# Routed rows by way of DRAM, six last experts in three fp32r passes, zeros in one wait, and a product moved

## What was changed

Rounds 0 to 7 no longer go through `back`: VectorE copies BY to SBUF, a transfer writes the 128 rows to a DRAM table, and at the end of round 7 GpSimd gathers five blocks of rows from that table by an index of row to place (rows that belong to no such round point to a row of zeros). VectorE adds the gathered rows to X. Rounds 8 and up keep `back`. The load of the attention's Wkv1 is issued after the gather's rows are used, since GT lies where it goes. In the last mixture, experts 2 to 7 of `up2` run as three fp32r passes, with the splits of weights and rows made by ScalarE (high), GpSimd and VectorE (low). Fifteen products of zeros are issued ahead of the second graph attention's gathering, and one of the eight-column products `logits2` moves between two experts.

```diff
             def back(r, last=False):
-                pe.wait_ge(pt_ready, r + 1)
-                for y, ready in ((yh, yh_ready), (yl, yl_ready)):
-                    pe.wait_ge(ready, r + 1)
+                pe.wait_ge(pt_ready, r - 7)
+                for y, ready, n in ((yh, yh_ready, r - 7), (yl, yl_ready, r + 1)):
+                    pe.wait_ge(ready, n)
...
                 down(e)
-                if e:
-                    back(e - 1)
...
+            keep_on("on3", 15, 2)
...
             logits2(2)
-            logits2(3)
...
             for e in range(2):
                 slot(psum.take(("up", e), "dve", slot=1 + e))
                 up2(e, [(0, 500)])
+                if e == 0:
+                    logits2(3)
...
             for e in range(2, 8):
                 slot(u)
-                up2(e, WIDE).then_inc(u.sem, 1)
+                if e < SPLIT2:
+                    up2(e, WIDE).then_inc(u.sem, 1)
+                else:
+                    pe.wait_ge(xt2_pad, 2)
+                    pe.wait_ge(xt2_lo, 4)
+                    pe.wait_ge(ew1_lo, e - SPLIT2 + 1)
+                    xs = [(XT2h[:, k, :], XT2l[:, k, :]) if k < 3 else (XT2h3, XT2l3) for k in range(4)]
+                    thrice(u, [(EW1h[e][:, k, :], EW1l[:, k, e, :], *xs[k]) for k in range(4)])
...
+            def from_dram():
+                for c in range(NT):
+                    dv.wait_ge(d_back, 16 * NT)
+                    ve.scalar_tensor_tensor(out=X[0:P, c, :], in0=GT[:, c, :], scalar=sc[0:P, 2, c:c + 1],
+                                            in1=X[0:P, c, :], op0=ALU.mult, op1=ALU.add).then_inc(x_gath, 1)
...
             for e in range(8):
-                sel_turned(e, 1024.0 * e)
-                low(e)
+                if e > 3:
+                    dv.wait_ge(d_rows[e % 4], 16 * (e // 4))
+                dv.wait_ge(by_full, e + 1)
+                ve.tensor_copy(ybuf[e % 4], BY).then_inc(yl_ready, 1)
                 if e == 0:
                     further()
+                    rows_in_dram()
...
+            def rows_low(n, a, b):
+                dv.wait_ge(xt2_hi, n)
+                ve.tensor_tensor(XT2l[:, :, a:b], XT2[:, 0:3, a:b], f32(XT2h[:, :, a:b]), ALU.subtract).then_inc(xt2_lo, 1)
+                ve.tensor_tensor(XT2l3[:, a:b], XT2[:, 3, a:b], f32(XT2h3[:, a:b]), ALU.subtract).then_inc(xt2_lo, 1)
+            rows_low(2, 0, 500)
             softmax8(full("logits2"), 2)
...
+            def weights_high():
+                ac.wait_ge(d_ew1, 64)
+                for e in range(SPLIT2, 8):
+                    copy(EW1h[e][:, :, :], EW1[:, :, e, :]).then_inc(ew1_hi, 1)
...
+            for c in range(NT):
+                ge.indirect_dma_start(GT[:, c, :], None, y_dram[:, :],
+                                      bass.IndirectOffsetOnAxis(ap=gidx[0:P, c:c + 1], axis=0)).then_inc(d_back, 16)
...
+            for e in range(SPLIT2, 8):
+                po.wait_ge(ew1_hi, e - SPLIT2 + 1)
+                ge.tensor_tensor(EW1l[:, :, e, :], EW1[:, :, e, :], f32(EW1h[e][:, :, :]), ALU.subtract).then_inc(ew1_lo, 1)
...
+                sp.wait_ge(yl_ready, r + 1)
+                ye.dma_start(y_dram[128 * r:128 * r + 128, :], ybuf[r % 4]).then_inc(d_rows[r % 4], 16)
```

More of the change, by code:

```diff
@@ L170, in build @@
         iz = sb("iz", [1, 1], I32)
+        gidx = sb("gidx", [128, NT], U32)
+        gint, gnum = sb("gint", [128, 2, NT], I32), sb("gnum", [128, 4, NT])
+        y_dram = nc.dram_tensor("y_dram", (1025, 512), F32, kind="Internal").ap()
         arena = (nc.sbuf_base + 63) // 64 * 64
@@ L275, in build @@
         d_wh = [sem("d_wh%d" % i) for i in range(4)]
-        d_out = sem("d_out")
+        d_out, d_zero, d_back = sem("d_out"), sem("d_zero"), sem("d_back")
+        d_rows = [sem("d_rows%d" % q) for q in range(4)]
+        gidx_ready, x_gath = sem("gidx_ready"), sem("x_gath")
         pool_const, pool_mix, pool_c, pool_xl, pool_xs, pool_wl = (
@@ L298, in build @@
         gl_ready, gate_ready = sem("gl_ready"), sem("gate_ready")
+        ew1_hi, ew1_lo, xt2_pad, xt2_hi, xt2_lo = (sem(n) for n in ("ew1_hi", "ew1_lo", "xt2_pad", "xt2_hi", "xt2_lo"))
         pool_x, nm_ready, brh_ready, br_ready = (sem(n) for n in ("pool_x", "nm_ready", "brh_ready", "br_ready"))
@@ L332, in build @@
         yh, yl = ([fr("y%s%d" % (x, q), oZ + 1024 * q + 512 * i, 512) for q in range(2)] for i, x in enumerate("hl"))
+        ybuf = [ar(29776 + 512 * q, 512) for q in range(4)]
+        GT = ar(35920, NT, 512, p=P)
         krow = ar(oZ + 2560, N)
@@ L366, in build @@
         XT2 = ar(oBV, 4, N)
+        SPLIT2 = 2
+        EW1h = {e: fr("EW1h%d" % e, 29776 + 512 * (e - 2) if e < 6 else 40016 + 512 * (e - 6), 4, 128) for e in range(SPLIT2, 8)}
+        EW1l = fr("EW1l", oRING, 4, 8, 128)
+        XT2h, XT2l = (fr("XT2%s" % x, o, 3, NP) for x, o in (("h", 46144), ("l", 19792)))
+        XT2h3, XT2l3 = (fr("XT2%s3" % x, o, NP) for x, o in (("h", 41040), ("l", 17944)))
         dsc = ar(oTM + 2500, NT, P, p=P)
@@ L751, in more @@
                     te.sem_inc(by_full, left)
-                    back(r - 1, True)
+                    if i:
+                        back(r - 1, True)
+                    else:
+                        for c in range(NT):
+                            te.matmul(PS[0:P, 512 * c:512 * c + 512], zer[0:P, 0:P], zer[0:P, :], start=False, stop=False,
+                                      skip_group_check=True).then_inc(rows_done, 1)
                     for _ in range(11):
@@ L758, in more @@
                     up(r, te.value_load(imore[0:1, 1, i:i + 1], min_val=0, max_val=N))
-                    back(r - 1)
+                    if i:
+                        back(r - 1)
                     down(r)
@@ L1572, in sel_turned @@
             def sel_turned(r, base):
-                if r > 1:
-                    dv.wait_ge(back_done, r - 1)
+                if r > 9:
+                    dv.wait_ge(back_done, r - 9)
                 ve.tensor_scalar(PTx[r % 2][:, :], krow, base, pcol[:, 0:1], ALU.subtract, ALU.is_equal).then_inc(pt_ready, 1)
             def low(r):
-                dv.wait_ge(yh_ready, r + 1)
+                dv.wait_ge(yh_ready, r - 7)
                 ve.tensor_tensor(yl[r % 2][:, :], BY, f32(yh[r % 2][:, :]), ALU.subtract).then_inc(yl_ready, 1)
             flag = ctx.enter_context(ve.register("more_dve"))
+            def from_dram():
[3 more added lines that the diff above has]
+                                            in1=X[0:P, c, :], op0=ALU.mult, op1=ALU.add).then_inc(x_gath, 1)
             def more(i):
@@ L1586, in more @@
                 with ve.If_lt(flag, 1):
-                    ve.wait_ge(pt_ready, r)
+                    if i == 0:
+                        had = dict(dv.have)
+                        from_dram()
+                        dv.have = had
+                    if i:
+                        ve.wait_ge(pt_ready, i)
                     ve.sem_inc(pt_ready, left)
@@ L1597, in more, with rows_in_dram @@
                     dv.have = had
+            def rows_in_dram():
+                i, e = gint[0:P, 0, :], gint[0:P, 1, :]
+                ef, place, first, q = (gnum[0:P, k, :] for k in range(4))
+                k = key[0:P, :]
+                t = step(ve.tensor_copy(i, k))
+                dv.wait_ge(*t)
+                t = step(ve.tensor_scalar(e, i, 10, None, ALU.arith_shift_right))
+                dv.wait_ge(*t)
+                t = step(ve.tensor_copy(ef, e))
+                dv.wait_ge(*t)
+                ve.scalar_tensor_tensor(out=q, in0=ef, scalar=-896.0, in1=k, op0=ALU.mult, op1=ALU.add)
+                t = step(ve.scalar_tensor_tensor(out=place, in0=ef, scalar=-1024.0, in1=k, op0=ALU.mult, op1=ALU.add))
+                dv.wait_ge(*t)
+                t = step(ve.tensor_scalar(first, place, 128.0, None, ALU.is_lt))
+                dv.wait_ge(*t)
+                t = step(ve.scalar_tensor_tensor(out=q, in0=q, scalar=1024.0, in1=first, op0=ALU.subtract, op1=ALU.mult))
+                dv.wait_ge(*t)
+                ve.tensor_scalar(gidx[0:P, :], q, 1024.0, None, ALU.add).then_inc(gidx_ready, 1)
             for e in range(8):
-                sel_turned(e, 1024.0 * e)
-                low(e)
+                if e > 3:
+                    dv.wait_ge(d_rows[e % 4], 16 * (e // 4))
+                dv.wait_ge(by_full, e + 1)
+                ve.tensor_copy(ybuf[e % 4], BY).then_inc(yl_ready, 1)
                 if e == 0:
                     further()
+                    rows_in_dram()
+            dv.wait_ge(*top)
             more(0)
-            dv.wait_ge(*top)
             for c in range(NT):
+                dv.wait_ge(x_gath, c + 1)
                 dv.wait_ge(rows_done, c + 1)
@@ L1817, in _ @@
             bias_low(eb2r[32:40, :], eb2[32:40, :], 4, 2.0)
+            rows_low(4, 500, N)
             for j in range(2):
@@ L1825, in hidden @@
                 i = full(("up", e))
```

(66 more changed lines are left out.)

## The program it belongs to

```python
def _L0_ffn_ref(x, Wr, br, W1, b1, W2, b2):       # top 1 of 8 experts, W1[e], W2[e]: 512 x 512
    xt = x.reshape(-1, h)
    probs = jax.nn.softmax(xt @ Wr + br, axis=-1)
    G = jnp.max(probs, axis=-1)
    idx = jnp.argmax(probs, axis=-1)
    h1 = jax.nn.relu(jnp.einsum('nh,ehf->nef', xt, W1) + b1)
    eo = jnp.einsum('nef,efh->neh', h1, W2) + b2
    Eout = jnp.take_along_axis(eo, idx[:, None, None], axis=1)[:, 0, :]
    y = G[:, None] * Eout
...
def _L1_ffn_ref(x, Wg, W1, b1, W2, b2):           # top 2 of 8 experts, W1[e]: 512 x 128
    probs = jax.nn.softmax(jnp.einsum('btd,de->bte', x, Wg), axis=-1)
    top_p, _top_i = jax.lax.top_k(probs, K)
    top_p = top_p / jnp.sum(top_p, axis=-1, keepdims=True)
    for i in range(K):
        w_in = x * top_p[..., i:i + 1]
        h = jax.nn.gelu(jnp.einsum('btd,edf->ebtf', w_in, W1) + b1[:, None, None, :], approximate=False)
        out = out + jnp.einsum('ebtf,efd->btd', h, W2) + b2_sum
```

## Where the time went without the edit

| what | value |
|---|---|
| time, median of 3 | 1030.66 us (1029.73 to 1030.75) |
| the profiled execution's own time | 1029.13 us |
| its span | 1027.3 us |
| TensorE busy | 964.6 us (94%) |
| VectorE, ScalarE, GpSimd busy | 550.4, 399.3, 92.2 us |
| ten `back` rounds, first and last product | 490.8 and 566.5 us |
| a round's ReLU on ScalarE (four pieces) | 1.14 us |
| `up2` of the last six experts | from 965.2 us, 26.13 us, 96 products |
| one 1 MB part of an expert, issue to landing | 7.6 us |

### Its profile

One profiled execution on the slowest core, in us unless ns is written; L12 is line 12 of the kernel. 1 busy time (PEld: TensorE's weight loads), 2 busy tenths in 40 slices (PEclk: granted clock), 3 DMA queues, 4 the chain that ended last, 5 costly groups with the idle time before them and its releaser, 6 DMA issues. The chain is left out here.

```text
span 1027.3 us, 12415 instructions
## 1 busy us (share of the span) xinstructions
PE 964.6 (94%) x4741; PEld 618.0 (60%) x4741; DVE 550.4 (54%) x1167; ACT 399.3 (39%) x668; POOL 92.2 (9%) x83
## 2 busy tenths in 40 slices
PE   4889888899999999999999899989999899999998
PEld 1345443285454494478776555989997644545665
DVE  6688887632247511442211772498777533657561
ACT  4568676221102210111221342368875553422340
POOL 0000000000020203100000000133431000022000
PEclk9899999899999999999999999999999899999999
DMA  9898979750000102063771200412102100220001
GB/s 323 330 369 328 313 305 374 280 211 1 1 20 1 51 10 75 0 225 110 247 299 41 88 1 10 161 42 82 42 2 92 73 1 3 85 82 1 1 1 50
DMA packets 50761, 121.48 MB, mean 118 GB/s; under 512 B 4482, under 2 KB 18564, under 8 KB 50686
## 3 DMA queue, kind: packets, MB, share of 16 engines
q1 hardware_dynamic: 50158, 119.36, 32.0%
q10 hardware_dynamic: 528, 1.05, 0.3%
HBM read 119.12 MB, written 1.28 MB: 117 GB/s over the span
## 5 line engine op out<-in xcount | busy, mean ns | idle before, releaser
L390 PE MATMUL PS<-AR 128*125 128x512 f32 (+9 forms) x1490 | 420.8, 439 | 6.8 <-issue 1.9
L390 PEld LDWEIGHTS PS<-AR 128*128 128x128 f32 (+3 forms) x1490 | 226.2, 192 | 176.8 <-issue 170.5
L423 PE MATMUL PS<-AR 128*32 128x512 f32 x576 | 89.7, 644 | 27.4 <-DMA AR<-in_basis 22.4
L1866 ACT ACTIVATE AR<-PS 128x500 f32<-128x500 f32 (+6 forms) x73 | 41.8, 577 | 168.9 <-PE PS L390 81.1
L1869 ACT ACTIVATE AR<-iota,AR 125x625 f16<-125x625 f16 x119 | 86.2, 811 | 34.1 <-PE PS L476 34.0
L423 PEld LDWEIGHTS PS<-AR 128*32 128x32 f32 x576 | 20.1, 114 | 84.3 <-issue 48.7
L1246 DVE TENSOR_SCALAR AR<-iota,AR 125x625 f16<-125x625 f16 x165 | 60.5, 444 | 17.6 <-PE PS L476 17.6
L474 PE MATMUL PS<-AR 125*125 125x512 f16 (+9 forms) x425 | 61.5, 302 | 3.2 <-issue 2.8
L474 PEld LDWEIGHTS PS<-AR 125*125 125x125 f16 x425 | 46.2, 142 | 21.7 <-issue 12.1
L2340 POOL TENSOR_TENSOR whl<-AR,whh 128x512 fp32r<-128x512 f32 x32 | 47.3, 1498 | 90.3 <-ACT whh L1866 90.3
L1727 DVE TENSOR_TENSOR HMl<-AR,HMh 128x626 fp32r<-128x626 f32 x64 | 50.6, 830 | 4.3 <-ACT HMh L1866 4.3
(11 more groups left out here) (292 smaller groups left out, 1445.3 us busy)
## 6 DMA issues: line engine op xcount, KB each, us to landing
AR<-in_basis SPq DMA_DIRECT2D x80, 768.0 KB, 7.9
AR<-in_L_ffn_W SPq DMA_DIRECT2D x20, 1024.0 KB, 7.5
AR<-in_L_gnn_Wh SPq DMA_DIRECT2D x8, 512.0 KB, 3.9
AR<-in_L_gnn_Wh SPq DMA_DIRECT2D x16, 256.0 KB, 4.4
AR<-in_L_mix_W_qkv SPq DMA_DIRECT2D x1, 3072.0 KB, 11.5
AR<-in_L_gnn_root SPq DMA_DIRECT2D x2, 1024.0 KB, 15.0
AR<-in_WkvT SPq DMA_DIRECT2D x1, 2048.0 KB, 12.0
AR<-in_L_gnn_W SPq DMA_DIRECT2D x1, 2048.0 KB, 8.5
```

The source lines that it names most:

```text
L390: ins = te.matmul(o, l, r, start=start and i == 0, stop=stop and i == len(pairs) - 1)
L423: ins = te.matmul(CB[32 * j:32 * j + 32, :], Am[:, l, m, 16 * (n % 2):16 * (n % 2) + 32], ring[:, at // 3, at % 3, :], start=m == quarter[ ...
L1866: return se.activation(o, i, ACT.Copy, scale=scale)
```

## Measured

Faster: a run takes 1.4% less time than it did.

The changed kernel takes 1016.07 us (median of 4, 1012.93 to 1019.86) against 1030.7 us (4 runs): ratio 0.9858, 95% interval 0.9829 to 0.9886. It is faster, by 14.6 us instead of the 21.7 us that were forecast, and just outside the forecast range (1003 to 1016). Profiled was an execution of 1015.51 us with a span of 1013.7 us.

A forecast was written before the change was run, and what follows sets the result against it. The prediction took TensorE to bound the kernel in both places where the change acts. It summed 1030.7 - 20 - 2 = 1008.7 and predicted 1009 us, 1003 to 1016 us in 8 of 10 cases.

The forecast's parts named there:

- the term for the rounds: First expert layer: taking ten products out of rounds 0 to 7 saves 21.6 us, 1.5 us given back, net 20 us.
- The other term: Last six experts 0.5 us, low clock stretches 0.9 and 1.6 us, against a softmax about 1 us later: together some 2 us.
- A way back: First expert layer: the ten products putting a round's rows back in order fill 2.7 us of TensorE (490.76 to 493.49).
- the ReLU of round 8: Between the products of round 8 nothing covers ScalarE's 1.14 us step any more: about 1.5 us given back.
- Writes and gather cost nothing: Row writes and the gather from DRAM should end while TensorE does rounds 8 and 9, so they cost nothing.
- The way to slower that I named: 252 GB/s as ceiling keeps rounds at 9.4 us, open gather costs ten: 1039 us; slower by over 0.2% had 0.04.
- TensorE's 5 us: Last six experts: 24 short products each save TensorE some 5 us, but VectorE's 3.88 us chain leaves about 0.5 us.
- GpSimd beside VectorE: Last mixture: GpSimd's subtractions beside VectorE's layer norm and the new splits may put the softmax off by about 1 us.
- The zeros and the moved product: Two stretches with clock 0.82 and 0.84: about 0.9 and 1.6 us to win back by zeros and parting the eight-column products.

## Looking back

### Why the prediction was wrong in size and right in direction

**The main cause of the measured outcome** is the way back that left TensorE in rounds 0 to 7. With the rows by way of DRAM alone the kernel took 1014.8 us, 0.9843 of the kernel before (0.9801 to 0.9884); with everything else alone it took 1030.3 us, 1.0003 (0.9976 to 1.0029). The stretch of the rounds went from 98.6 to 84.0 us, 14.6 us. The other stages about cancel: between the two profiles, the part ahead of the rounds lost 2.8 us, the part after them 0.7 us and the end 0.9 us, and the stretch before the last transposes won 3.4 us, which with the 14.6 us makes the 13.6 us between the two spans. That the two medians also lie 14.6 us apart, to the tenth, is chance, as the runs of one kernel spread over 7 us.

**The step that failed is the term for the rounds: 21.6 us saved, 1.5 us given back, net 20.** It measured 14.6, and that is 5.4 us of the 7.1 us by which the forecast was off (21.7 against 14.6). The saving was taken too large and what was given back too small. The other term, 2 us for the last mixture and the two low stretches of the clock, is the rest: everything but the rows, tried alone, showed no gain (1.0003).

- *A way back does not cost 2.7 us.* I took the time from the start of its first product to the start of the next round's first product. Products overlap in the records, and the fp32 products ahead were still running when that first start was recorded (until 500.66 us by the records, with the start at 500.09). From one round to the next it is 9.33 us before and 7.01 us after, so 2.3 us for ten products, and 8 x 2.3 = 18.5 us. The difference of two whole periods is free of that error.
- *More than the ReLU lost its cover.* I gave back 1.5 us for the ReLU of round 8, and that was right: TensorE's recorded wait was 1.23 us, and from start to start that round took 8.47 us (530.09 to 538.56) instead of 7.01, 1.46 us more. Two other waits I put at nothing. The output products of round 7 now follow those of round 6 directly and wait 0.94 us for VectorE to empty their bank; and the last way back waits 2.03 us instead of 0.78, because VectorE adds the gathered rows before it makes that round's matrix. The three recorded waits together give back 3.4 us (1.23 + 0.94 + 1.25); 18.5 - 3.4 = 15.1, within 0.5 us of the 14.6 measured. About 0.2 us of that half microsecond is the difference between 1.46 and 1.23; if the other new wait costs as much beyond its record, which is an estimate, little is left.

**"Writes and gather cost nothing" was nearly right.** Writing and reading back end 1.2 us too late: with the gather reading rows that lay ready, the rounds, counted from their first bias product, were 1.2 to 1.3 us shorter (78.8 us against 80.0 and 80.1), and the wait was 0.78 us again. The way to slower that I named, with a gather left open and a round held at 9.4 us by weights at a ceiling of 252 GB/s, did not occur: a round took 7.01 us, 332 GB/s were moved and TensorE waited for no weight.

**The three passes: right that TensorE's 5 us would not show, wrong that 0.5 us would remain.** Three fp32r passes instead of plain fp32 in the last six experts end TensorE's work on the last experts sooner (21.0 us from 950.94 to 971.94, against 26.1 us), but VectorE's chain of 3.88 us an expert delivers the low parts of the split hidden values, which the next products need, no sooner. TensorE waited 0.8 and 2.9 us for them, and ran at half clock after it. With plain fp32 instead, the stretch from the last transposes to the end took 71.1 us, with the passes 73.2 (two further profiles of either kind, with the clock low once more ahead of these products, took 72.2 and 72.3 us against 74.7 and 75.3). With the passes and the products put in an order that fills the waits it took 68.3 us and the clock stayed at 1.00; the whole kernel took 1011.3 us, which its runs do not yet tell apart from the changed kernel's 1016.1. So it was the order of the products behind the passes, not the passes, that cost the gain. The granted clock after the wait fits one of its two levels, 1.2 GHz: a product every 0.43 us for those that else take 0.23 us. The Trainium skill (TensorE: Matmul & The Clock Gate, Part 1) says that the throttled clock is the default and that activity releases it; the trace agrees, with 0.83 in the window behind that wait and 1.00 where the wait was filled. Not every low stretch here follows a wait: in the profile before the clock was 0.84 from 940 to 950 us, with TensorE recorded busy throughout.

**GpSimd beside VectorE: forecast to put the softmax off by 1 us, and it did.** VectorE's timeline of the kernel before, that of the changed kernel, and GpSimd's there:

```profile
946.69 0.69 DVE L1182 SCALAR_TENSOR_TENSOR AR<-AR 125x512 f32<-125x512 f32 x1
947.41 0.69 DVE L1798 TENSOR_TENSOR X<-X,AR 125x512 f32<-125x512 f32 x1
```

```profile
933.86 1.65 DVE L1212 SCALAR_TENSOR_TENSOR AR<-AR 125x512 f32<-125x512 f32 x1
935.54 1.65 DVE L1866 TENSOR_TENSOR X<-X,AR 125x512 f32<-125x512 f32 x1
```

```profile
933.34 10.32 POOL L2455 TENSOR_TENSOR EW1l<-AR,EW1h 128x512 fp32r<-128x512 f32 x6 [7.66 <-ACT EW1h L1944]
```

While GpSimd subtracts, operations of VectorE that take 0.69 us in the profile before take 1.65 us; in the kernel without the three passes, where GpSimd has nothing to subtract then, they take 0.69 us again. The softmax of the last mixture starts 3.58 us after the last transposes (944.13 - 940.55) instead of 2.35 us (957.36 - 955.01, and 942.97 - 940.62 without the three passes): 1.2 us, where 1 us was forecast. Half of it reached the end of the chain: VectorE's first low part came 15.6 us after those transposes in the changed kernel and 14.5 us in the kernel without the three passes, its last one 41.2 and 40.6 us after them. The Trainium skill (SBUF — State Buffer, "Who interferes with whom") says that VectorE and GpSimd share a pair of ports, and that a VectorE operation with two inputs in SBUF contends with a GpSimd operation that reads SBUF; the trace agrees, 1.65 us against 0.69.

**The zeros and the moved product: no time is shown for them, though the clock did rise.** In the profile before, two stretches had a clock of 0.82 and 0.84, and I counted 2.5 us for them. In the first, ahead of the second attention's gathering, the clock was 1.00 in all five profiles with the fifteen zeros, and low in both without them (0.82 from 805 to 810 us before; 0.89 from 785 to 800 us in the kernel with the rows alone, where TensorE was busy for only 10.5 of the 15 us). The time did not follow: from the last head's first layer to the last transposes the kernel before took 177.0 us and the changed kernel 173.6, but the kernel with the rows alone, with neither zeros nor the moved product, took 173.6 us as well. At the neighbouring eight-column products, where the profile before had 0.84, that kernel had a clock of 1.00. What the two edits bring over many executions stays open; they were not tried one at a time.

**The rest is spread at the start of the kernel.** Up to the rounds' first bias product, seven profiles of unequal kernels took 472.9 to 480.8 us, with no order by what was changed, and the profile before happened to be the fastest. In that stretch TensorE waits 22.4 us for the first layers' weights in the profile before and 26.8 us in the one of the changed kernel. The kernel with everything but the rows, which has no DRAM table, came to that point as late (475.5 us) as the changed one (475.7 us).

### What to carry to other kernels

Take the price of a block of work in a busy loop from the difference of two whole periods, not from the first start of the block to the first start of what follows, where slower work ahead still runs in the records. When a block leaves a loop, list what it covered (a copy that frees a bank, an activation, a landing) and charge each as a wait. An engine made faster ahead of a slower chain needs other work moved into the gap: the same products in another order turned a loss of 2 us into a gain of nearly 3 us here (71.1 us without the passes, 73.2 with them, 68.3 with the waits filled, one profile each).

### What the hardware showed beyond that

A wait of 2.9 us cost more than itself: from 980.86 to 983.41 us seven products started 0.43 us apart instead of 0.23. Low stretches of the clock are not fixed to a place in the program: at the same neighbouring eight-column products one profile shows 0.84 and another 1.00. Five gathers of 125 rows of 2 KB took GpSimd 1.5 us each from start to start, and the last had landed 5.7 us after its issue began. Beside GpSimd's subtractions a TENSOR_SCALAR of VectorE with one input of 125x512 also went from 0.55 to 1.14 us, while a BATCH_NORM_STATS2 on the same rows stayed at 0.69 us.
